# Sandwich kernel on one core: the last batch's output product on f32 operands, the feed-forward part of batch 6 behind it, own buffers for the closing chain, z in 4 KB pieces

## The chip, the cores and the metric

The kernel runs on one core of a Trainium2 chip. The metric is device time in microseconds; the run's time is that of the one core. Five engines work from queues of their own, each in order, and wait for one another by semaphores: TensorE (PE), VectorE (DVE), ScalarE (ACT), GpSimd (POOL) and SyncE (SP), which here only issues DMA transfers.

## The reference, cut to what matters

```python
# x: (8, 512, 128); 16 heads of 64; Wq, Wk, Wv, Wg: (128, 1024); Wo: (1024, 128)
n = layernorm(x)
q, k = elu(n @ Wq) + 1, elu(n @ Wk) + 1;  v = n @ Wv;  g = sigmoid(n @ Wg + bg)     # split in heads
kv = sum_n k[n] v[n]^T;  ksum = sum_n k[n]
z = 1 / max(q . ksum, 1e-6)
out = (q * 64**-0.5) @ kv * z * g
x1 = x + layernorm(out @ Wo)
m = layernorm(x1);  prev = m shifted by one token, 0 in front
xr = mu_r * m + (1 - mu_r) * prev;  xk = mu_k * m + (1 - mu_k) * prev
y = x1 + layernorm(sigmoid(xr @ W_r.T) * (relu(xk @ W_k.T) ** 2 @ W_v.T))
```

All in f32, with eight batches of 512 tokens.

## The kernel before, in words

The eight batches go one behind the other, B = 8, C = 128 channels on the partitions or 128 tokens on them, NT = 4 token tiles, NC = NK = 8 column chunks of 512. A product of the attention part is made exact enough by splitting both operands in a high and a low part (`split_matmul`, L276): three matmuls, high by high, high by low and low by high (lines 278, 279, 280). The high part is a rounding on ACT (`round_k` L798, `round_o` L831), the low part the remainder on POOL (`rest_k` L1629 writes `k_lo`, `rest_o` L1635 writes `o_lo`). Small products and transposes run on plain f32.

For one batch b, on PE: `transpose_x`, `project_k` 0 to 7 (each followed by `exp_k` on ACT and `elu_k` on DVE), `add_ktx` 0 to 7 (sum of k times x), `ktv` (times Wv), `project_q` 0 to 7 (`exp_q`, `elu_q`), `project_g` 0 to 7 (`tanh_g` on ACT), `denominators` (q by ksum, L416), four `numerators` (L428), each for two chunks, and `project_out` 0 to 7 (L456), which sums the eight chunks of gated output by Wo in one bank. On DVE: `take_den` and `reciprocals` give 1 / denominator, SP writes it to `z_all` in DRAM and reads it back spread over 64 partitions a head (`spread_z`, L237); `gate_numerator` (L1244) multiplies by the gate, `gate_z` (L1250) by z. The feed-forward part of a batch, `tail_attn`, `residual1`, `moments_x1`, `norm_x1`, `tail_x2`, `shift_k`, `shift_r`, `tail_k`, `tail_r`, `tail_v`, `mix`, `moments_mix`, `norm3`, `residual2`, runs one to two batches later between the products of others. `rsqrt_attn`, `rsqrt_x1` and `rsqrt_mix` on POOL (L1590) give the root of each of its three layer norms.

A projection takes one of two banks in turn, and so waits for the chunk two before it:

```python
need(pe, k_ready, b, NK, i - 1)          # project_k, i >= 2: elu_k(b, i - 2) is done
need(pe, gn_ready, b, NC, 2 * p - 2)     # numerators p of the last batch
```

The order of the work is written out by hand, an engine at a time: `first` (batch 0), `body` (batch b's attention, b - 1's output product, b - 2's feed-forward part; run for b = 1 to 6, of which 2 to 5 stand in a loop) and `final` (batch 7, and what is left of 5 and 6). PE's are at L535, L579 and L638, ACT's at L923, L969 and L1028, DVE's at L1387, L1428 and L1482, POOL's at L1679, L1696 and L1723. B - 1 = 7 is the last batch, B - 2 = 6 the one before.

Behind the last `project_out` stands the closing chain, the feed-forward part of batch 7 alone, in two halves of 256 tokens (h = 0, 1) so that engines overlap: `end_take_attn`, `end_attn`, `end_moments_attn`, `end_rsqrt_attn`, `end_residual1`, `end_moments_x1`, `end_rsqrt_x1`, `end_norm_x1`, `end_x2`, `end_prev_k` and `end_prev_r`, `end_shift_k` and `end_shift_r`, `end_k`, `end_r`, `end_relu`, `end_kact`, `end_v`, `end_take_r`, `end_mix`, `end_moments_mix`, `end_rsqrt_mix`, `end_centre_mix`, `end_residual2`, and the store. It uses the buffers of the batches before (`tail`, `mix_t`, `stats3` and others) and waits in each first half until they are free. In it PE runs fourteen filler matmuls on zeros (`warm_end`, L336), whose result nobody reads.

`spread_z` before (`recip` holds the reciprocals, four token tiles 32 rows apart):

```python
for t in range(NT):
    sp.dma_start(z_all[:, P * t:P * t + P], recip[DW * t:DW * t + H, :]).then_inc(z_out, 16)
need(sp, z_out, b, 16 * NT, 16 * NT)
for i in range(QUADS):
    for s in range(2):
        sp.dma_start(z[D * s:D * s + D, 2 * i:2 * i + 2, :],
                     z_all.rearrange("(c s) n -> s c n", s=2)[s:s + 1, 2 * i:2 * i + 2, :]
                     .to_broadcast([D, 2, T])).then_inc(z_in[i], 16)
```

## Time and profile before

| what | value |
|---|---|
| median of three runs | 364.27 us (363.2 to 367.45) |
| the profiled execution | 360.85 us |
| its span, first to last instruction | 359.0 us |
| busy in the span: PE, DVE, ACT, POOL | 339.1, 287.4, 268.8, 241.8 us |
| mean granted clock of PE | 0.990 of 2.4 GHz |
| DMA | 26.79 MB, mean 75 GB/s |

The profile is one execution, read as a timeline: each row is an instruction or some merged ones of an engine, with its start in the span, its length, its source line, and in brackets the idle time of the engine just before it and what ended that. Matmuls are pipelined: a row shows the time from start to modelled end, and the next one starts earlier. "PEld" is the load of stationary operands, "PEclk" the clock that PE was granted, 1.00 for the higher of its two levels (2.4 GHz) and 0.50 for the lower (1.2 GHz); a stretch with both has a value in between. "Busy" of a stretch says nothing of the pace in it.

### The profile page before, as it was taken

To read this page: it belongs to the slowest core of one execution; us is meant where nothing else is said; L and a number is where in the kernel's file an instruction comes from. 1 tells how busy PE (TensorE), PEld (TensorE's weight loads), DVE (VectorE), ACT (ScalarE), POOL (GpSimd) and SP (SyncE) were. 2 spreads that over 40 slices of the span, in tenths; PEclk is the share of its full clock that TensorE was granted. 3 is DMA by queue.
4 is the path that set the end of the run, shared out by engine and by line. 5 is a ranking of instruction groups with operands and counts; after the bars stand their busy time and mean duration, and the time that the engine had idled before them with its cause. 6 is when DMAs were issued, how large, how long until landed. Compare 5 with 4: busy or idle time off the path is not lost. (4 is left out here: it accounts for less than half of the span.)

```text
span 359.0 us, 7656 instructions
## 1 busy us (share of the span) xinstructions
PE 339.1 (94%) x2271; PEld 243.0 (68%) x2271; DVE 287.4 (80%) x691; ACT 268.8 (75%) x476; POOL 241.8 (67%) x252
## 2 busy tenths in 40 slices
PE   5999999999999999999999999999999989997753
PEld 4776667775888578875788477865788458754533
DVE  5877399769987899869887899779986898579665
ACT  6976786668976898679876898679868897658322
POOL 2481469926976678946976677856975479826833
PEclk9999999999999999999999999999999999999996
DMA  7500190009300580009200670019100750066001
GB/s 259 144 3 1 46 231 22 1 6 222 73 0 3 124 204 0 3 18 229 79 0 0 146 179 0 0 42 238 47 3 4 171 123 4 2 160 136 3 1 58
DMA packets 26752, 26.79 MB, mean 75 GB/s; under 512 B 3553, under 2 KB 18017, under 8 KB 26722
## 3 DMA queue, kind: packets, MB, share of 16 engines
q1 hardware_dynamic: 26048, 26.03, 30.1%
q10 hardware_dynamic: 674, 0.40, 0.4%
q8 instruction: 14, 0.23, 0.3%
q14 instruction: 16, 0.13, 0.1%
HBM read 24.06 MB, written 2.36 MB: 74 GB/s over the span
## 5 line engine op out<-in xcount | busy, mean ns | idle before, releaser
L1632 POOL TENSOR_TENSOR k_lo<-k,k_hi 128x512 fp32r<-128x512 f32 x64 | 88.0, 1399 | 28.1 <-ACT k_hi L801 27.9
L1638 POOL TENSOR_TENSOR o_lo<-gate_out,o_hi 128x512 fp32r<-128x512 f32 x64 | 86.3, 1377 | 13.0 <-ACT o_hi L834 13.0
L809 ACT ACTIVATE e<-bank,minus 128x512 f32<-128x512 f32 x64 | 43.5, 686 | 22.7 <-PE bank L280 21.8
L1253 DVE TENSOR_TENSOR gate_out<-gate_out,z 128x512 f32<-128x512 f32 x64 | 54.5, 888 | 0.5 <-DMA z<-z_all 0.2
L278 PE MATMUL bank<-xt_hi,whi 128*128 128x512 f32 x128 | 53.7, 419 | 0.0
L1215 DVE SCALAR_TENSOR_TENSOR q<-e,bank 128x512 f32<-128x512 f32 x64 | 43.5, 682 | 12.5 <-ACT e L809 11.7
L820 ACT ACTIVATE gate_out<-bank,bias 128x512 f32<-128x512 f32 x64 | 42.1, 689 | 13.9 <-PE bank L280 13.5
L280 PE MATMUL bank<-xt_hi,wlo 128*128 128x512 f32 x128 | 50.7, 396 | 0.0
L279 PE MATMUL bank<-xt_lo,whi 128*128 128x512 f32 x128 | 50.6, 396 | 0.0
L795 ACT ACTIVATE e<-bank,minus 128x512 f32<-128x512 f32 x64 | 42.3, 684 | 8.7 <-PE bank L280 8.5
L1209 DVE SCALAR_TENSOR_TENSOR k<-e,bank 128x512 f32<-128x512 f32 x64 | 42.6, 684 | 3.5 <-ACT e L795 3.0
L834 ACT ACTIVATE o_hi<-gate_out 128x512 fp32r<-128x512 f32 x64 | 38.4, 625 | 8.8 <-DVE gate_out L1253 6.0
L1247 DVE SCALAR_TENSOR_TENSOR gate_out<-gate_out,bank 128x512 f32<-128x512 f32 x64 | 40.8, 678 | 1.7 <-PE bank L451 1.7
L801 ACT ACTIVATE k_hi<-k 128x512 fp32r<-128x512 f32 x64 | 37.6, 625 | 1.1
L451 PE MATMUL bank<-q,kv 64*64 64x512 f32 x256 | 33.0, 608 | 0.0
L1594 POOL TENSOR_TENSOR rstd<-var_eps,power 128x4 f32<-128x4 f32 x28 | 28.8, 1030 | 2.2
L278 PE MATMUL bank<-o_hi,whi_o 128*128 128x512 f32 x64 | 29.2, 457 | 0.8 <-POOL o_lo L1638 0.8
L278 PEld LDWEIGHTS bank<-xt_hi,whi 128*128 128x128 f32 x128 | 24.1, 188 | 8.7 <-issue 1.8
L278 PE MATMUL bank<-whi,xt_hi 128*128 128x512 f32 x64 | 29.0, 453 | 0.4 <-DVE k L1209 0.4
L1592 POOL TENSOR_TENSOR var_eps<-mv,eps 128x4 f32<-128x4 f32 x28 | 5.6, 199 | 33.3 <-DVE mv L1135 33.3
L280 PEld LDWEIGHTS bank<-xt_hi,wlo 128*128 128x128 f32 x128 | 24.0, 188 | 5.7
L278 PEld LDWEIGHTS bank<-whi,xt_hi 128*128 128x128 f32 x64 | 12.0, 187 | 23.1 <-DVE k L1209 15.1
(124 smaller groups left out, 688.4 us busy)
## 6 DMA issues: line engine op xcount, KB each, us to landing
z<-z_all SPq DMA_DIRECT2D x64, 256.0 KB, 5.4
x_res<-in_L_attn_x_dram SPq DMA_DIRECT2D x8, 256.0 KB, 7.1
x_in<-in_L_attn_x_dram SPq DMA_DIRECT2D x7, 256.0 KB, 6.9
out_dram<-y_out SPq DMA_DIRECT2D x6, 256.0 KB, 6.9
tail<-in_L_attn_Wk_dram SPq DMA_DIRECT2D x1, 512.0 KB, 4.8
tail<-in_L_attn_Wq_dram SPq DMA_DIRECT2D x1, 512.0 KB, 5.8
tail<-in_L_attn_Wg_dram SPq DMA_DIRECT2D x1, 512.0 KB, 6.6
tail<-in_L_attn_Wv_dram SPq DMA_DIRECT2D x1, 512.0 KB, 7.4
```

What stands on the lines that cost most here:

```text
L278: pe.matmul(dst, s_hi, m_hi, start=start, stop=False)
L279: pe.matmul(dst, s_hi, m_lo, start=False, stop=False)
L280: return pe.matmul(dst, s_lo, m_hi, start=False, stop=stop)
L795: act.activation(e[:, i % RING, :], kbank(b, i)[:, :], ACT.Exp, bias=minus1[:, 0:1]).then_inc(ek_ready, 1)
L809: act.activation(e[:, c % RING, :], ybank[c % 2][:, :], ACT.Exp, bias=minus1[:, 0:1]).then_inc(eq_ready, 1)
L820: act.activation(th[:, c, :], gbank[c][:, :], ACT.Tanh, bias=bias[:, c:c + 1], scale=0.5).then_inc(th_ready, 1)
L1209: dve.scalar_tensor_tensor(k[:, i % RING, :], e[:, i % RING, :], 1.0, kbank(b, i)[:, :], ALU.min, ALU.max).then_inc(k_ready, 1)
L1215: dve.scalar_tensor_tensor(q[:, c, :], e[:, c % RING, :], 1.0, ybank[c % 2][:, :], ALU.min, ALU.max).then_inc(q_ready, 1)
L1247: dve.scalar_tensor_tensor(th[:, c, :], th[:, c, :], 1.0, banks[c % 2][:, :], ALU.add, ALU.mult).then_inc(gn_ready, 1)
L1253: dve.tensor_tensor(o[:, c, :], th[:, c, :], z[:, c, :], ALU.mult).then_inc(o_ready, 1)
L1632: pool.tensor_tensor(k_lo[:, i % RING, :], k[:, i % RING, :], k_hi[:, i % RING, :].bitcast(F32), ALU.subtract).then_inc(klo_ready, 1)
L1638: pool.tensor_tensor(o_lo[:, c % RING, :], o[:, c, :], o_hi[:, c % RING, :].bitcast(F32), ALU.subtract).then_inc(olo_ready, 1)
```

## The change

The output product of the last batch gets a form of its own, `end_project_out`: one f32 matmul a chunk, with the gated output `o` and the centred f32 weights `wo_f` as they are. `wo_f` therefore has a buffer of its own (it lay in `th`). `round_o(B - 1, c)` and `rest_o(B - 1, c)` are gone. The odd chunks' multiplication by z goes to POOL (`end_gate_z`); DVE keeps the even ones. `tail_k`, `tail_r` and `tail_v` of batch B - 2 stand behind the last output chunk, between the steps of the closing chain, and with them `shift_r`, `shift_k`, `take_k`, `square_k`, `take_r`, `mix`, `moments_mix`, `rsqrt_mix` and `norm3` of that batch in the other queues. `warm_end` is no longer called. The closing chain has buffers of its own, in `z` and `e`, which are free by then, and small tiles for its third layer norm; `end_zero` clears the first column of its two shifted tiles, and the waits for the old buffers are gone. The rows of `z_all` are sorted so that two chunks of one half are neighbours: the reciprocals are written by one transfer in place of four, and each of the eight that spread z copies a piece of 4 KB to 64 partitions in place of two of 2 KB. `first`, `body` and `final` of all queues but SP's are written in another order; `project_g` 1 and 2 of a batch move into the next body, behind `denominators`. `numerators`, their waits and the arithmetic of the batches are as before.

```diff
-        z_all = nc.dram_tensor("z_all", (H, T), F32).ap()
+        z_all = nc.dram_tensor("z_all", (DW, T), F32).ap()
...
-        wo_f = th[:, NC - 2:NC, :].rearrange("p s n -> p (s n)")
+        wo_f = sb("wo_f", [P, HD])[:, :]
...
-        last_x1, last_y = x_res[1], x2n
+        last_x1 = x_res[1]
+        last_at, last_xr, last_xk, last_rt, last_pk, last_pr = (z[:, n, :] for n in range(6))
+        last_x2n = last_y = z[:, 6, :].rearrange("p (t c) -> p t c", c=C)
+        last_relu, last_kact, last_mixt = (e[:, n, :] for n in range(3))
+        last_mixc = e[:, 3, :].rearrange("p (t c) -> p t c", c=C)
+        stats4, mv4, rstd4 = sb("stats4", [P, NT, 6]), sb("mv4", [P, NT, 2]), sb("rstd4", [P, NT])
+        var_eps4 = sb("var_eps4", [P, NT])
...
-                for t in range(NT):
-                    sp.dma_start(z_all[:, P * t:P * t + P], recip[DW * t:DW * t + H, :]).then_inc(z_out, 16)
-                need(sp, z_out, b, 16 * NT, 16 * NT)
+                sp.dma_start(z_all.rearrange("h (t n) -> t h n", t=NT), recip[:, :]).then_inc(z_out, 16)
+                need(sp, z_out, b, 16, 16)
                 for i in range(QUADS):
                     for s in range(2):
-                        sp.dma_start(z[D * s:D * s + D, 2 * i:2 * i + 2, :],
-                                     z_all.rearrange("(c s) n -> s c n", s=2)[s:s + 1, 2 * i:2 * i + 2, :]
-                                     .to_broadcast([D, 2, T])).then_inc(z_in[i], 16)
+                        sp.dma_start(z[D * s:D * s + D, 2 * i:2 * i + 2, :].rearrange("p c n -> p (c n)"),
+                                     z_all[0:H, :].rearrange("(s c) n -> s (c n)", s=2)[s:s + 1, 2 * T * i:2 * T * (i + 1)]
+                                     .to_broadcast([D, 2 * T])).then_inc(z_in[i], 16)
...
+            def end_project_out(c):
+
+                if c == 0:
+                    pe.wait_ge(x1_ready, NT * (B - 1))
+                    pe.wait_ge(wo_cent, 2)
+                if c % 2:
+                    pe.wait_ge(last["o"], c // 2 + 1)
+                else:
+                    pe.wait_ge(o_ready, NC * (B - 1) + c // 2 + 1)
+                pe.matmul(dbank[:, :], wo_f[:, P * c:P * c + P], o[:, c, :],
+                          start=c == 0, stop=c == NC - 1).then_inc(o_used, 1)
...
                 if h == 0:
-                    act.wait_ge(xk_ready, B - 1)
-                    act.wait_ge(xr_ready, B - 1)
+                    act.wait_ge(last["zero"], 1)
...
-                round_o(b - 1, 0)
+                exp_k(b, 4)
                 round_k(b, 2)
-                exp_k(b, 4)
...
+            def end_zero():
+
+                dve.wait_ge(o_ready, NC * (B - 1) + NC // 2)
+                dve.wait_ge(last["o"], NC // 2)
+                dve.memset(last_pk[:, 0:1], 0.0)
+                dve.memset(last_pr[:, 0:1], 0.0).then_inc(last["zero"], 1)
...
+            def end_gate_z(c):
+                pool.wait_ge(gn_ready, NC * (B - 1) + c + 1)
+                pool.wait_ge(z_in[c // 2], 32 * B)
+                pool.tensor_tensor(o[:, c, :], th[:, c, :], z[:, c, :], ALU.mult).then_inc(last["o"], 1)
```

DVE's queue in `final`, from the last numerators' pairs on, is `gate_numerator` 2 and 3 behind `residual1` and `moments_x1` of B - 2, then `gate_z` 0, 2, 4 and 6 between `gate_numerator` 4 to 7, `shift_r` and `shift_k` of B - 2, and the closing chain, in which `mix` and `moments_mix` of B - 2 stand behind `end_residual1(1)`.

Three places show the new order. First PE's queue from the last output chunk to the end. Of before; `o_hi`, `o_lo`, `whi_o` and `wlo_o` are the split operands of the output product, `calm` the zeros of the fillers, `cst` the identity for transposes, `tail` the shared buffers, `wm_t` the three small weights:

```order
L280 MATMUL bank6<-o_hi,wlo_o 128x512
L505 MATMUL bank0<-cst,tail 128x128 x2
L505 MATMUL bank1<-cst,tail 128x128 x2
L330 MATMUL bank5<-calm 128x512 x14
L505 MATMUL bank2<-cst,tail 128x128 x2
L505 MATMUL bank3<-cst,tail 128x128 x2
L509 MATMUL bank4<-tail,wm_t 128x256
L509 MATMUL bank5<-tail,wm_t 128x256
L491 MATMUL bank6<-wm_t,tail 128x128 x2
L491 MATMUL bank1<-wm_t,k_act 128x128 x2
L491 MATMUL bank0<-wm_t,tail 128x128 x2
L491 MATMUL bank2<-wm_t,k_act 128x128 x2
```

And now, where `gate_out` is `o`, and `z` and `e` hold the chain's own buffers:

```order
L485 MATMUL bank6<-gate_out,wo_f 128x512 x2
L290 MATMUL bank7<-cst,tail 128x128 x4
L485 MATMUL bank6<-gate_out,wo_f 128x512 x6
L523 MATMUL bank0<-cst,z 128x128 x2
L504 MATMUL bank7<-tail,wm_t 128x512
L523 MATMUL bank1<-cst,z 128x128 x2
L509 MATMUL bank7<-wm_t,tail 128x128 x4
L509 MATMUL bank7<-wm_t,k_act 128x128 x4
L523 MATMUL bank2<-cst,z 128x128 x2
L523 MATMUL bank3<-cst,z 128x128 x2
L527 MATMUL bank4<-z,wm_t 128x256
L509 MATMUL bank6<-wm_t,z 128x128 x2
```

The split products and the fillers are gone, and three products of batch 6 (on bank7: `tail_k`, then `tail_r`, then `tail_v`) stand between and behind the halves of the first transposes.

Second, PE's queue in the last batch at `project_k` 4. Of before, from there to `tail_x2(B - 3)` (bank7 from `tail`):

```order
L278 MATMUL bank0<-whi,xt_hi1 128x512
L279 MATMUL bank0<-wlo,xt_hi1 128x512
L280 MATMUL bank0<-whi,xt_lo1 128x512
L451 MATMUL bank6<-q,kv 64x512 x2
L451 MATMUL bank7<-q,kv 64x512 x2
L278 MATMUL bank1<-whi,xt_hi1 128x512
L279 MATMUL bank1<-wlo,xt_hi1 128x512
L280 MATMUL bank1<-whi,xt_lo1 128x512
L278 MATMUL bank4<-k_hi,xn_hi 128x512
L279 MATMUL bank4<-k_lo,xn_hi 128x512
L280 MATMUL bank4<-k_hi,xn_lo 128x512
L284 MATMUL bank7<-cst,tail 128x128 x4
```

And now, from `numerators` 3 (bank6 and bank7 from `q` and `kv`) on:

```order
L457 MATMUL bank6<-q,kv 64x512 x2
L457 MATMUL bank7<-q,kv 64x512 x2
L284 MATMUL bank0<-whi,xt_hi1 128x512
L285 MATMUL bank0<-wlo,xt_hi1 128x512
L286 MATMUL bank0<-whi,xt_lo1 128x512
L284 MATMUL bank1<-whi,xt_hi1 128x512
L285 MATMUL bank1<-wlo,xt_hi1 128x512
L286 MATMUL bank1<-whi,xt_lo1 128x512
L284 MATMUL bank0<-whi,xt_hi1 128x512
L285 MATMUL bank0<-wlo,xt_hi1 128x512
L286 MATMUL bank0<-whi,xt_lo1 128x512
L284 MATMUL bank1<-whi,xt_hi1 128x512
```

`project_k` 4 to 7 follow one another on bank0 and bank1, with nothing between them.

Third, ACT's queue in a body (the one for batch 6), from `exp_k` 0 and 1 on; `e` is written by the exponentials, `k_hi` by the roundings of k, `o_hi` by those of o, `tail` here by `norm_x1`. Of before:

```order
L795 ACTIVATE e<-bank,minus 128x512 x2
L801 ACTIVATE k_hi<-k 128x512 x2
L795 ACTIVATE e<-bank,minus 128x512 x2
L871 ACTIVATE tail<-x_res,nmr,rstd 128x128 x4
L834 ACTIVATE o_hi<-gate_out 128x512
L801 ACTIVATE k_hi<-k 128x512
L795 ACTIVATE e<-bank,minus 128x512 x2
L801 ACTIVATE k_hi<-k 128x512 x2
```

And now:

```order
L812 ACTIVATE e<-bank,minus 128x512 x2
L818 ACTIVATE k_hi<-k 128x512 x2
L812 ACTIVATE e<-bank,minus 128x512 x2
L886 ACTIVATE tail<-x_res,nmr,rstd 128x128 x4
L812 ACTIVATE e<-bank,minus 128x512
L818 ACTIVATE k_hi<-k 128x512
L812 ACTIVATE e<-bank,minus 128x512
L818 ACTIVATE k_hi<-k 128x512 x2
```

The rounding of o is gone from here, and `exp_k` 4 stands ahead of `round_k` 2.

## Rows read from the trace of the kernel before

**Rows 1.** Windows: us, busy us (instructions) of each engine, PEclk, DMA share, GB/s
```profile
150.00:195.00 45.00, 45.00 (x352) 33.49 (x354) 36.94 (x99) 37.15 (x69) 31.56 (x35) 1.00 0.28 65
...
340.00:350.00 10.00, 6.04 (x25) 4.09 (x24) 6.60 (x28) 2.27 (x5) 3.54 (x8) 0.92 0.00 1
```

**Rows 2.** PE's timeline: start, us, engine, line, operation, out<-in, count [idle <-releaser]
```profile
295.22 1.02 PE L486 MATMUL bank<-tail,wm_t 128*128 128x512 f32 x2
...
296.31 0.39 PE L279 MATMUL bank<-xt_lo,whi 128*128 128x512 f32 x1
296.54 0.39 PE L280 MATMUL bank<-xt_hi,wlo 128*128 128x512 f32 x1
```

**Rows 3.** PE's timeline in the last batch: rows behind an idle, last chunk
```profile
315.36 0.66 PE L284 MATMUL bank<-cst,tail 128*128 128x128 f32 x4 [0.69 <-ACT tail L839]
...
325.32 0.66 PE L284 MATMUL bank<-cst,tail 128*128 128x128 f32 x4 [1.61 <-ACT tail L871]
...
329.23 1.10 PE L486 MATMUL bank<-tail,wm_t 128*128 128x512 f32 x2 [0.48 <-DVE tail L1284]
...
333.62 1.13 PE L491 MATMUL bank<-wm_t,k_act 128*128 128x128 f32 x8 [1.00 <-ACT tail L856]
...
337.03 0.48 PE L278 MATMUL bank<-o_hi,whi_o 128*128 128x512 f32 x1 [0.19 <-POOL o_lo L1638]
...
338.27 0.47 PE L278 MATMUL bank<-o_hi,whi_o 128*128 128x512 f32 x1 [0.30 <-POOL o_lo L1638]
...
338.82 0.39 PE L280 MATMUL bank<-o_hi,wlo_o 128*128 128x512 f32 x1
```

**Rows 4.** DVE's timeline: `mix` and moments of batch 6, and the closing chain
```profile
335.66 0.67 DVE L1291 SCALAR_TENSOR_TENSOR mix_t<-tail,bank 128x512 f32<-128x512 f32 x1
...
337.39 0.38 DVE L1135 BATCH_NORM_AGGREGATE mv<-stats 128x2 f32<-128x6 f32 x4 [0.15 <-DVE stats L1131]
...
343.80 0.58 DVE L1313 SCALAR_TENSOR_TENSOR x_res<-bank,rstd,x_res 128x128 f32<-128x128 f32 x2
...
345.56 0.58 DVE L1328 TENSOR_SCALAR tail<-x_res,mv,rstd 128x128 f32<-128x128 f32 x2
346.74 0.60 DVE L1328 TENSOR_SCALAR tail<-x_res,mv,rstd 128x128 f32<-128x128 f32 x2 [0.60 <-POOL rstd L1662]
...
355.58 1.15 DVE L1383 SCALAR_TENSOR_TENSOR tail<-mix_c,rstd,x_res 128x128 f32<-128x128 f32 x4
```

**Rows 5.** The page's costliest groups: count | busy, mean ns | idle, releaser
```profile
L1253 DVE TENSOR_TENSOR gate_out<-gate_out,z 128x512 f32<-128x512 f32 x64 | 54.5, 888 | 0.5 <-DMA z<-z_all 0.2
```

**Rows 6.** ScalarE's timeline in a body, behind `norm_x1` and `round_o`
```profile
127.67 0.61 ACT L801 ACTIVATE k_hi<-k 128x512 fp32r<-128x512 f32 x1
128.19 1.25 ACT L795 ACTIVATE e<-bank,minus 128x512 f32<-128x512 f32 x2
```

**Rows 7.** POOL's timeline: k_lo in a body; o_lo and `rsqrt_mix` at the end
```profile
128.44 8.45 POOL L1632 TENSOR_TENSOR k_lo<-k,k_hi 128x512 fp32r<-128x512 f32 x6 [1.94 <-ACT k_hi L801]
...
332.22 5.90 POOL L1638 TENSOR_TENSOR o_lo<-gate_out,o_hi 128x512 fp32r<-128x512 f32 x4 [0.45 <-ACT o_hi L834]
338.09 0.19 POOL L1592 TENSOR_TENSOR var_eps<-mv,eps 128x4 f32<-128x4 f32 x1
...
339.68 0.20 POOL L1600 TENSOR_TENSOR nmr<-neg_mean,rstd 128x4 f32<-128x4 f32 x1
```

**Rows 8.** PE's timeline: `add_ktx` 6 in a body; two waits of `final`
```profile
135.75 0.40 PE L278 MATMUL bank<-k_hi,xn_hi 128*128 128x512 f32 x1
...
287.94 0.51 PE L278 MATMUL bank<-whi,xt_hi 128*128 128x512 f32 x1 [0.41 <-DVE k L1209]
...
290.43 0.63 PE L284 MATMUL bank<-cst,tail 128*128 128x128 f32 x4 [0.81 <-DVE gate_out L1247]
```

**Rows 9.** A window in the closing chain, columns as in rows 1
```profile
348.00:350.00 2.00, 1.55 (x3) 1.00 (x4) 1.47 (x4) 1.13 (x3) 0.00 (x0) 0.58 0.00 0
```

**Rows 10.** PE's timeline: the closing chain's k products, both halves
```profile
348.45 2.24 PE L509 MATMUL bank<-tail,wm_t 128*128 128x256 f32 x4 [0.61 <-DVE tail L1337]
```

More of the change, by code:

```diff
@@ L532, in end_v @@
                     pe.wait_ge(last["xr"], 1)
-                token_product(last_v[h], 2, k_act, range(NT)[tiles(h)]).then_inc(last["mv"], 1)
+                token_product(last_v[h], 2, last_kact, range(NT)[tiles(h)]).then_inc(last["mv"], 1)
             def first():
                 warm_start()
+                transpose_x0(0)
                 centre("k", 0)
+                centre("k", 1)
                 transpose_x0(1)
-                transpose_x0(0)
-                centre("k", 1)
                 centre("q", 0)
@@ L560, in first @@
                 project_q(0, 0, 1)
+                transpose_wm()
+                add_ktx(0, 3)
+                project_q(0, 0, 2)
+                project_q(0, 0, 3)
                 add_ktx(0, 4)
                 add_ktx(0, 5)
-                project_q(0, 0, 2)
-                project_q(0, 0, 3)
-                add_ktx(0, 6)
                 project_q(0, 0, 4)
                 project_q(0, 0, 5)
-                transpose_wm()
+                add_ktx(0, 6)
                 add_ktx(0, 7)
@@ L1554, in final @@
                 end_residual1(1)
+                mix(B - 2)
+                moments_mix(B - 2)
+                end_norm_x1(0)
                 end_moments_x1(1)
-                end_norm_x1(0)
+                end_zero()
                 end_norm_x1(1)
                 end_shift_k(0)
+                end_shift_r(0)
                 end_shift_k(1)
-                end_shift_r(0)
+                end_kact(0)
                 end_shift_r(1)
-                end_kact(0)
+                end_mix(0)
                 end_kact(1)
-                end_mix(0)
                 end_moments_mix(0)
@@ L1757, in final @@
                 end_rsqrt_x1(0)
+                rsqrt_mix(B - 2)
                 end_rsqrt_x1(1)
```

388 lines of the change are left out of this document (174 added, 214 removed).

## Prediction

> **What bounds the kernel now.** I read the stretches first, for every engine's busy time: between 150 and 195 us TensorE (PE) is busy for all 45.00 us at clock 1.00, and between 340 and 350 us for only 6.04 [rows 1]. So the middle is a queue of matmuls, one behind the other, and an edit there changes the time only if it adds or removes PE work or makes PE wait. The end is a chain of small steps through all engines. The second view, PE's timeline, gives the pace: a 128x512 matmul on split operands starts 0.23 to 0.235 us behind the one before, so a product of three costs 0.705. A plain f32 product of that size, which the trace shows as two records, and one split matmul behind it take 295.22 to 296.31 = 1.09, so the f32 product alone costs 0.855 [rows 2]. The third is PE's idle time in the last batch: 0.69, 1.61, 0.48, 1.00, 0.19 and 0.30 us, 4.27 in all, for another engine to prepare an operand [rows 3]. Such an idle is counted from the shown end of the matmul in front, 0.40 behind its start, where a busy PE starts the next after 0.235; so each costs 0.16 more, 5.2 in all. The last output chunk ends at 338.82 + 0.39 = 339.21. I call that point t0. The fourth view is VectorE's (DVE's) timeline behind it: the closing chain runs to 355.58 + 1.15 = 356.73, 17.5 us [rows 4]; a store and the end of the program take 2.3 more.
>
> All sums are made against the profiled execution, 360.85 us with its 359.0 of span. The three timed runs have a median of 364.27 (363.2 to 367.45); I add the same difference to it. A measurement of this kernel can tell about 1%, 3.6 us, from no change.
>
> **The change, part by part, in the order of the program.**
>
> *Start, +0.3 (-0.5 to +1.0).* PE has the same products in another order. DVE now takes the statistics of the second half of the first batch behind the first half's normalisation, some 0.7 us (for four tiles a product with its moments runs from 335.66 to 337.77, 2.1 us, of which 0.67 is the product [rows 4]; half of the rest). PE's two centring products of 0.855 stand between the two halves' transposes and cover nearly all of that chain. What is left I put at 0.2, and 0.1 for a wait that the reordered tail of the first batch may add. There is no row for either.
>
> *The six bodies, +0.5 (0 to +2.7).* The moved `denominators`, `project_g` and `tail_attn` are the same PE work, and the single store of the reciprocals in place of four, like the 4 KB pieces of z, only makes z earlier: DVE waited for z 0.2 us in all 64 multiplications [rows 5], so I cost it at nothing. If the transfers came out slower, the first to wait would be the last batch's multiplications, where those 0.2 us were; what covers them now is the issue that comes earlier by the three stores. One edit works against PE. ScalarE now does `exp_k(b, 4)` ahead of `round_k(b, 2)`. Before, the rounding stood at 127.67 and the exponential at 128.19, when PE had delivered it [rows 6]; now the rounding waits behind it until about 128.25, and the run of six k_lo on GpSimd (POOL), which began at 128.44 and took 8.45 (1.41 each), begins some 0.45 later [rows 7]. PE takes the fifth of them at 135.75 [rows 8]; before it was done at 128.44 + 5 x 1.41 = 135.5, a margin of 0.25. So between 0 and 0.45 us a body is lost. I take 0.08, near the lower end, since the rows of before show no wait of PE for k_lo at all.
>
> *The last batch up to its denominators, +0.6 (-1.0 to +2.5).* Two waits go, 0.41 and 0.81 [rows 8] and twice 0.16, together 1.5: the second was for `tail_x2(B - 3)`, which now stands four products later. New ones come. `project_k` 4 to 7 stand in one piece: number 6 needs `elu_k` 4, which needs the exponential of number 4, 0.16 + 0.67 + 0.67 and 0.1 of signals = 1.6 us behind its end (two exponentials take 1.25 together [rows 6], and DVE's step on the same tile is as long), and one product of 0.7 lies between; three roundings that now stand ahead of the exponential push it by 0.4. That is 1.3. Six `gate_z` in one piece (mean 888 ns [rows 5], less while POOL rests) stand before `elu_k` 6, for which `project_q` 0 waits: 0.6. `add_ktx` 7 right in front of `ktv`: 0.2. New 2.1, gone 1.5.
>
> *From the denominators to t0, -5.6 (-6.5 to -4.0).* The last batch's output product takes `o` and the centred f32 `Wo` directly. Eight roundings on ScalarE and eight remainders on POOL go, and with them two of the six waits, those for `o_lo`; the other four were for steps of batch B - 2 that now stand later in PE's queue. All six: -5.2. Four multiplications by z move to POOL and are done while PE is behind: the eighth is due at about 331, and PE comes to it at about 333. Eight f32 products for 24 split ones: 8 x (0.855 - 0.705) = +1.2. `tail_k`, `tail_r` and `tail_v` of batch B - 2 leave this stretch: 0.855 + 0.8 + 0.8 = -2.5. One wait is new: `numerators` 3 needs `gate_numerator` 3, and DVE does that behind two others (1.3), `residual1` (1.1), the moments (1.4) and 1.3 for its own pair = 5.1 from the first numerators on, while PE has three products and two numerators, 4.2: +0.9. Behind it in PE's queue stand `project_g` 7 and the eight output products, so all of the end waits with it.
>
> *The closing chain, +2.2 (+0.8 to +4.5).* What left the stretch above comes back here. `tail_k` between the two halves of the transposes delays the second half by 0.3, which a wait for POOL hides. `mix` and the moments of B - 2 (2.1 us [rows 4]) now stand behind `end_residual1(1)`, which ended at 344.38, t0 + 5.2. So `end_norm_x1(0)` starts at t0 + 7.3 instead of 345.56, t0 + 6.35. On POOL `rsqrt_mix(B - 2)` (338.09 to 339.88, 1.8 us [rows 7]) stands between the two halves of `end_rsqrt_x1` and cannot start before those moments: t0 + 7.4 to 9.2, then 1.0 for the second half's root. `end_norm_x1(1)` ends at t0 + 10.8; before it ended at 347.34, t0 + 8.1. From there the first half's work, already under way, gives 0.8 back: 2.7 - 0.8 = +1.9. The own buffers of the chain remove waits that had long been met, so I cost them at nothing.
>
> The fourteen filler matmuls go too. Before, the granted clock was 0.92 over the stretch from 340 to 350 us [rows 1] and 0.58 from 348 to 350 [rows 9], in a chain that keeps PE busy for 6.04 of 10 us; the four records of the first k products took 2.24 us there [rows 10], against some 1.0 if 0.855 is halved for their 256 columns and the usual tail added, twice. Now PE has `tail_r` and `tail_v` until about t0 + 5, and then two gaps of 2.5 us. I take +0.3, between nothing and 1.8. The Trainium skill (TensorE: Matmul & The Clock Gate, What's actually happening) says that the throttled clock is the default and that activity releases it. By that rule taking fillers out speaks against this change, and the trace agrees as far as the fall at 348 goes; with the whole chain at the lower level the sum would be 1.2 worse.
>
> **The sum.** 0.3 + 0.5 + 0.6 - 5.6 + 2.2 = -2.0: 358.9 for the profiled execution, 362.3 on the median.
>
> **The rivals.**
> - *The new waits don't come.* ScalarE and DVE run far enough ahead, so that bodies and start cost nothing, the last batch gains 0.8 before its denominators and 6.2 behind them, and the closing chain costs 1.2: -5.8, 358.5. For it: every one of the new waits hangs on margins of under 1 us. Against it: `project_k` 4 to 7 back to back cannot be without a wait of 0.9.
> - *The clock stays down from t0 + 5 on.* PE's products of the closing chain all run at the lower level: -2.0 + 1.2 = -0.8, 363.5. For it: the fall that before shows at 348 [rows 9]. Against it: half of the old chain ran so too.
> - *Slower: POOL's k_lo set the pace of the bodies.* Place: the six k_lo of each body. If the full 0.45 us passes through to PE and each k_lo takes 1.48, as the o_lo did beside DVE's multiplications (5.90 for four [rows 7]), a body loses 0.45 + 6 x 0.07 = 0.87, all six 5.2 in place of 0.5: +2.7, 367.0. It decides from 0.4 us a body on; there the gain is gone. Against it: no wait of PE for k_lo in before.
> - *The z pieces of 4 KB are no faster.* Then that part doesn't do what it says, and the time is the forecast's, since z isn't waited for.
>
> **How the numbers follow.** Forecast, with z faster or not, 0.45; no new waits 0.28; clock 0.15; slower 0.12. The likeliest's own range, half of the bounds of its terms on each side, is 359.5 to 365.5. The range that should hold 8 in 10 reaches to the first rival's 358.5 and half way to the slower one's bounds, 366.3. Faster by over 1% means 360.6 or less: the first rival and a little of the forecast, 0.32. Slower by over 1% means 367.9 or more: 0.09, for the slower rival stands at 367.0 and its upper part above. Within 1%: 0.59.
>
> **What would show it.** Right: the wait rows of PE behind `gate_out` and `tail` in the last batch gone, the last output chunk's end 4 us earlier, the span from there to the last DVE row 19 to 20 us, an idle of about 1 us ahead of `project_k` 6, and `k_lo` as a releaser of PE for a few tenths. Wrong: bodies longer by more than 0.3 us each, any wait for z in the last batch, t0 later than 337, or a closing chain under 18 us.

## The result, and the profile after

| what | before | after |
|---|---|---|
| median of four runs each | 363.74 us (363.09 to 367.45) | 359.13 us (358.58 to 360.07) |
| ratio, 95% interval | | 0.9875 (0.9836 to 0.9913) |
| profiled execution, span | 360.85, 359.0 us | 358.58, 356.8 us |
| PE, DVE, ACT, POOL busy | 339.1, 287.4, 268.8, 241.8 us | 337.2, 285.3, 264.6, 240.4 us |

The change is worth 1.25%, 4.6 us between the medians, and 2.3 us between the two profiled executions. The forecast was 362.3 with a range of 358.5 to 366.3: the time lies inside, near its lower end, and the sign is right; it falls among the cases of over 1% that had a chance of 0.32, as far as the interval tells. The two differences, 4.6 and 2.3, are the point of this case: the traces follow the forecast to within about 0.5 us in each term, the medians don't.

PE's timeline shows the denominators of batch 0, 6 and 7. Of before:

```profile
35.84 1.95 PE L423 MATMUL bank<-q,ksum_w 128*32 128x128 f32 x64
...
273.30 1.96 PE L423 MATMUL bank<-q,ksum_w 128*32 128x128 f32 x64
...
311.82 1.96 PE L423 MATMUL bank<-q,ksum_w 128*32 128x128 f32 x64
```

And of after:

```profile
34.37 1.96 PE L429 MATMUL bank<-q,ksum_w 128*32 128x128 f32 x64
...
271.53 1.95 PE L429 MATMUL bank<-q,ksum_w 128*32 128x128 f32 x64
...
312.31 1.95 PE L429 MATMUL bank<-q,ksum_w 128*32 128x128 f32 x64
```

With these and t0 (339.21 before, 334.64 after) the two traces compare stretch by stretch. Products that the change only carried across a mark are taken out: `project_g` 1 and 2 (1.41), `tail_attn` (0.42), an output product (0.705).

| stretch | before | after | like for like | forecast |
|---|---|---|---|---|
| start to the first denominators | 35.84 | 34.37 | -0.1 | +0.3 |
| first to seventh (six bodies) | 237.46 | 237.16 | +0.1 | +0.5 |
| seventh to last denominators | 38.52 | 40.78 | +1.1 | +0.6 |
| last denominators to t0 | 27.39 | 22.33 | -5.8 | -5.6 |
| t0 to the end of the span | 19.8 | 22.2 | +2.4 | +2.2 |
| sum | 359.0 | 356.8 | -2.2 | -2.0 |

The rows behind the last three lines, in PE's timeline of after (before's are [rows 3, 8]):

```profile
289.75 0.50 PE L284 MATMUL bank<-whi,xt_hi 128*128 128x512 f32 x1 [1.28 <-DVE k L1211]
...
295.17 0.50 PE L284 MATMUL bank<-xt_hi,whi 128*128 128x512 f32 x1 [0.58 <-DVE k L1211]
...
310.03 1.46 PE L393 MATMUL bank<-wv_aug,ktx 128*64 128x66 f32 x32
...
325.35 1.09 PE L457 MATMUL bank<-q,kv 64*64 64x512 f32 x8 [0.88 <-DVE gate_out L1249]
...
329.32 5.32 PE L485 MATMUL bank<-gate_out,wo_f 128*128 128x512 f32 x12
335.11 0.44 PE L523 MATMUL bank<-cst,z 128*128 128x128 f32 x2 [0.47 <-ACT z L900]
...
342.86 0.69 PE L523 MATMUL bank<-cst,z 128*128 128x128 f32 x2 [2.70 <-DVE z L1335]
345.82 0.69 PE L523 MATMUL bank<-cst,z 128*128 128x128 f32 x2 [2.27 <-DVE z L1335]
```

All six waits of [rows 3] are gone. In their place stand the three that were forecast, for `project_k` 6 (1.28, forecast 1.3), `project_q` 0 (0.58, 0.6) and `numerators` 3 (0.88, 0.9). Behind t0, beside the closing chain, batch 6's products wait again, 0.47 ahead of `tail_r` and 0.78 ahead of `tail_v`. Six output products in a row take 5.32. The closing chain in DVE's timeline of after, which answers to [rows 4]:

```profile
340.20 0.69 DVE L1293 SCALAR_TENSOR_TENSOR mix_t<-tail,bank 128x512 f32<-128x512 f32 x1 [0.41 <-PE bank L509]
340.92 0.87 DVE L1133 BATCH_NORM_STATS2 stats<-mix_t 128x6 f32<-128x128 f32 x4
341.94 0.38 DVE L1137 BATCH_NORM_AGGREGATE mv<-stats 128x2 f32<-128x6 f32 x4
342.23 0.57 DVE L1335 TENSOR_SCALAR z<-x_res,mv,rstd 128x128 f32<-128x128 f32 x2
...
345.16 0.60 DVE L1335 TENSOR_SCALAR z<-x_res,mv,rstd 128x128 f32<-128x128 f32 x2 [1.55 <-POOL rstd L1660]
...
353.32 1.16 DVE L1379 SCALAR_TENSOR_TENSOR z<-e,rstd,x_res 128x128 f32<-128x128 f32 x4
```

`end_norm_x1(0)` starts at t0 + 7.6 (forecast 7.3), the second half's ends at t0 + 11.1 (10.8). The stretches (columns as in [rows 1]) show the middle as full as before, and the closing chain at a lower clock, 0.66 for 0.92. The second window begins 0.8 behind t0 in before and 5.4 behind it here; counted from t0, the clock is 0.76 for 0.91 from 5 to 10 us behind it, and 0.56 for 0.75 from 10 to 15.

```profile
150.00:195.00 45.00, 45.00 (x359) 32.89 (x358) 37.16 (x96) 35.54 (x66) 32.04 (x34) 1.00 0.26 66
340.00:350.00 10.00, 5.03 (x22) 3.88 (x20) 5.93 (x25) 4.63 (x11) 4.12 (x8) 0.66 0.01 2
```

The page's group for z, whose row before ended in "0.5 <-DMA z<-z_all 0.2" [rows 5], names no wait any more (its mean is longer, 933 ns for 888):

```profile
L1255 DVE TENSOR_TENSOR gate_out<-gate_out,z 128x512 f32<-128x512 f32 x60 | 54.6, 933 | 0.0
```

### The profile page after: what moved, and what is told of

The parts are those of the page before. It is cut to its first block and busy times, and to the rows that moved or that the text cites. A ratio compares the mean times of both kernels' runs of the same rounds, so it can differ in the third digit from the quotient of the medians.

```text
span 356.8 us, 7547 instructions
## 1 busy us (share of the span) xinstructions
PE 337.2 (95%) x2249; PEld 238.2 (67%) x2249; DVE 285.3 (80%) x689; ACT 264.6 (74%) x468; POOL 240.4 (67%) x248
## 5 line engine op out<-in xcount | busy, mean ns | idle before, releaser
L1631 POOL TENSOR_TENSOR o_lo<-gate_out,o_hi 128x512 fp32r<-128x512 f32 x56 | 79.0, 1443 | 1.4 <-ACT o_hi L849 1.4
L826 ACT ACTIVATE e<-bank,minus 128x512 f32<-128x512 f32 x64 | 43.5, 689 | 22.2 <-PE bank L286 18.1
L835 ACT ACTIVATE gate_out<-bank,bias 128x512 f32<-128x512 f32 x64 | 43.9, 688 | 17.8 <-PE bank L286 17.4
L284 PE MATMUL bank<-xt_hi,whi 128*128 128x512 f32 x128 | 55.4, 433 | 0.7 <-DVE k L1211 0.6
L812 ACT ACTIVATE e<-bank,minus 128x512 f32<-128x512 f32 x64 | 42.9, 686 | 11.5 <-PE bank L286 10.8
L849 ACT ACTIVATE o_hi<-gate_out 128x512 fp32r<-128x512 f32 x56 | 33.2, 629 | 4.9 <-DVE gate_out L1255 4.6
L285 PEld LDWEIGHTS bank<-xt_lo,whi 128*128 128x128 f32 x128 | 24.2, 189 | 5.3 <-issue 0.7
```

The costliest lines, as they stand in the source:

```text
L284: pe.matmul(dst, s_hi, m_hi, start=start, stop=False)
L285: pe.matmul(dst, s_hi, m_lo, start=False, stop=False)
L812: act.activation(e[:, i % RING, :], kbank(b, i)[:, :], ACT.Exp, bias=minus1[:, 0:1]).then_inc(ek_ready, 1)
L826: act.activation(e[:, c % RING, :], ybank[c % 2][:, :], ACT.Exp, bias=minus1[:, 0:1]).then_inc(eq_ready, 1)
L835: act.activation(th[:, c, :], gbank[c][:, :], ACT.Tanh, bias=bias[:, c:c + 1], scale=0.5).then_inc(th_ready, 1)
L1631: pool.tensor_tensor(o_lo[:, c % RING, :], o[:, c, :], o_hi[:, c % RING, :].bitcast(F32), ALU.subtract).then_inc(olo_ready, 1)
```

## The experiments

The theory: the terms of the forecast, as the traces have them. Its rival, from the second experiment on: the transfers of z, costed at nothing, make the rest of the difference between the medians. Traces are compared with the changed kernel's first trace. The ratios are to runs of the kernel before on the same chip; times of different experiments may come from different chips.

**The kernel before, once more** (no edit).

> The kernel before, profiled once more, with nothing changed. The forecast added to the profiled execution the 3.4 us by which the timed median stood above it. If the profiled execution (360.85) was just a fast one, this one comes out near the timed 363 to 364, and the excess shows in a lower granted clock in the closing chain (its share: up to 1.5 us) or as waits of PE for o_lo in the bodies (0.3 to 0.5 us a body, up to 3 us in all). If profiled executions are always faster than timed ones, it comes out within 0.5 of 360.85 again.

Measured: 364.57, span 362.8, 3.8 us above the first trace. By the same marks: 0.9 at the start, 1.7 in the bodies, 0.3 in the last batch, 0.85 in the closing chain (clock 0.50 from 10 to 15 us behind t0, for 0.75). So waits and the clock both, but the largest part is one that the first trace hardly shows. PE's, DVE's and POOL's timelines of this execution, and behind them DVE's row of the first trace for the same place:

```profile
36.77 1.96 PE L423 MATMUL bank<-q,ksum_w 128*32 128x128 f32 x64
...
252.06 0.51 PE L278 MATMUL bank<-whi,xt_hi 128*128 128x512 f32 x1 [1.52 <-DVE k L1209]
```

```profile
249.02 2.39 DVE L1253 TENSOR_TENSOR gate_out<-gate_out,z 128x512 f32<-128x512 f32 x2 [0.69 <-DMA z<-z_all]
```

```profile
249.06 3.49 POOL L1632 TENSOR_TENSOR k_lo<-k,k_hi 128x512 fp32r<-128x512 f32 x2 [1.96 <-ACT k_hi L801]
```

```profile
246.10 2.67 DVE L1253 TENSOR_TENSOR gate_out<-gate_out,z 128x512 f32<-128x512 f32 x4
```

In the body of batch 6 DVE waits 0.69 for the third chunk of z; `elu_k` stands behind that `gate_z`, and PE idles 1.52 for `k`: first to seventh denominators take 239.17 in place of 237.46. The wait more than doubles on its way, since the two multiplications behind it now run beside POOL's `k_lo` and take 2.39, where four took 2.67 in the first trace. No `o_lo` wait grew. And 360.85 was a rare execution: none of the 53 timed runs of before, on all chips, was under 362.88 (median 366.15, up to 368.63). The chip of that first execution is not on record.

**z as before in the changed kernel, and z as changed in the kernel before.**

```diff
-  sp.dma_start(z_all.rearrange("h (t n) -> t h n", t=NT), recip[:, :]).then_inc(z_out, 16)
+  for t in range(NT):
+      sp.dma_start(z_all[:, P * t:P * t + P], recip[DW * t:DW * t + H, :]).then_inc(z_out, 16)
...
```

(and the eight reads and the order of the heads as before; the second kernel has the opposite edit.)

> The changed kernel with the transfers of z as before: four stores of the reciprocals, pieces of 2 KB, rows of z_all in the old order. Theory of the forecast (z is not waited for, its part is worth nothing): the time stays within 0.5 of the changed kernel's, 359.1 timed, with the same spread (358.6 to 360.1). Rival, from the second profile of before, where VectorE waited 1.2 us for z and PE then 2.2 us for k: the margin of z is a few tenths, executions differ in it, and the timed median rises by 1 to 3 us with a spread of 3 us or more, while single executions without a wait stay at 359.

> The kernel before with the changed transfers of z alone: one store of the reciprocals, 4 KB pieces, rows of z_all sorted. Theory of the forecast: no change against before (ratio 1.00). Rival (margin of z): all executions come out like the quick profiled one of before, 360.5 to 361.5, in place of a median of 363.7 to 366; spread under 1.5 us; no wait of VectorE for z in its trace. Between: half of that, if the fast store helps and the order of gate_z before needs more.

Measured: z as before makes the changed kernel 360.41 (359.63 to 360.72); the changed kernel itself had 359.13, and 358.86 (358.10 to 360.02) on a later chip. z as changed makes the kernel before faster by itself: 362.88 (362.23 to 365.10) against 366.70, ratio 0.9914 (0.9879 to 0.9949); nine of its ten runs are under 364, three of the thirteen without it. So z is worth something in the kernel before. In the changed kernel the times alone don't settle it: they come from different chips, and the ratios to before, 0.9849 (0.9776 to 0.9922) with the old z, 0.9875 and 0.9804 with the new, overlap. The rival's spreads were missed too: 1.1 us in place of 3 or more in the first kernel, 2.9 in place of 1.5 at most in the second, whose median lies above the 360.5 to 361.5 that it named. The stretch from the first to the seventh denominators tells it without the timer: ten traces of the changed kernel's bodies with the new z (the changed kernel twice, eight experiments) give 236.97 to 237.16; the one with the old z gives 238.01, and its DVE timeline has the wait, in the same body, so there the old z costs 0.9:

```profile
244.93 1.40 DVE L1255 TENSOR_TENSOR gate_out<-gate_out,z 128x512 f32<-128x512 f32 x1 [0.53 <-DMA z<-z_all]
```

The bodies of before give 237.46 and 239.17 with the old z, 237.45 with the new one (which still waits 0.77 for z in the last batch). SP's timeline of that body shows what differs. The changed kernel with the old z (the reciprocals are done at 236.09):

```profile
236.12 2.73 SPq L248 DMA_DIRECT2D z_all<-recip  x4
239.88 5.15 SPq L252 DMA_DIRECT2D z<-z_all  x8
```

And the changed kernel itself (done at 236.42):

```profile
236.45 0.59 SPq L248 DMA_DIRECT2D z_all<-recip  x1
238.96 4.97 SPq L252 DMA_DIRECT2D z<-z_all  x8
```

From the reciprocals to the first read it is 3.79 with four stores and 2.54 with one. In the body that begins the reads at 159 us the same step takes 2.8 and 2.65, so the one store saves 0.15 there. It saves 0.23 to 0.26 for four other batches, nothing for the last, and 1.24 and 1.25 in the bodies of batches 1 and 6, where the four took 2.69 and 2.73 in place of 1.74; why they did there stays open. In the two traces of before they took 1.73 in the body of batch 6, and there the eight reads were slow to issue, 6.01 and 6.19 for 5.15; with the new z in the kernel before it was 5.83. So the two kernels don't lose the time at the same step. A read lands no faster: 5.8 us from issue in the median with the old pieces, 5.9 with the new. So pieces of 4 KB are not faster, as the fourth rival had it, and z is worth something all the same. The two halves of the edit, one store and larger pieces, were not tried apart.

**The output product on split operands again.**

```diff
-  end_project_out(c)                 # PE, c = 0 to 7
+  project_out(B - 1, c)
-  end_gate_z(c)                      # POOL, odd c
+  rest_o(B - 1, c)                   # POOL, all c; ACT: round_o(B - 1, c); DVE: gate_z for all c
```

> The changed kernel with the last batch's output product as before: split operands, eight roundings on ScalarE, eight remainders on POOL, all eight z multiplications on DVE. Theory of the forecast: PE's own work falls by 8 x 0.15 = 1.2 us, but the remainders of 1.45 us each stand one behind the other on POOL from 326.2 on, so the last ends at 337.8 or later; the last output chunk ends at 338.5 to 339 in place of 334.64, and the run is 3.5 to 4.5 us longer than the changed kernel's 358.58. Rival: the operands come early enough, since batch 6's products are gone from here, and the run is 1.2 us shorter.

Measured: 368.36, ratio 1.0095 (1.0055 to 1.0134), span 366.3; t0 at 343.94, 9.3 later. The direction is the theory's, the size twice that. POOL's timeline:

```profile
328.92 4.70 POOL L1642 TENSOR_TENSOR o_lo<-gate_out,o_hi 128x512 fp32r<-128x512 f32 x3 [2.86 <-ACT o_hi L849]
336.63 6.22 POOL L1642 TENSOR_TENSOR o_lo<-gate_out,o_hi 128x512 fp32r<-128x512 f32 x5 [3.01 <-ACT o_hi L849]
```

POOL is not busy from 326.1 on but waits 2.86 for the first rounding (behind `norm_x1` and `tanh_g` 7 on ACT), and 3.01 again, since the later roundings stood behind `take_prev_k` and `take_prev_r`, which wait for PE's `tail_x2`, which stands behind two output products that wait for `o_lo`. PE waited 7.0 for `o_lo` in all. Behind these waits its granted clock fell, to 0.50 from 332 to 334 and to 0.59 and 0.56 from 338 to 342; how much of the 9.3 that is was not separated. The f32 product costs 0.15 a chunk more on PE and takes two engines out of the loop. Another order of ACT's roundings was not tried, so what the split product costs at its best is not shown.

**Batch 6's three products ahead of the last output chunk again.**

```diff
+  tail_k(B - 2)                      # PE: behind end_project_out(5)
+  tail_r(B - 2); tail_v(B - 2)       # behind end_project_out(6)
...
+  mix(B - 2); moments_mix(B - 2)     # DVE: ahead of end_moments_attn(0)
```

> The changed kernel with the three products of batch 6's feed-forward part, its mix, moments and root ahead of the last output chunk again; all else as changed. Theory of the forecast: the end of the last output chunk moves back by the products' 2.5 us, to 337.1 (up to 0.5 more for a wait among them), and the closing chain gets 1.9 us shorter; net +0.6 (0 to +1.5) against 358.58. Rival: the move itself is where the gain is, since PE waits inside the output chunks for these steps as before (1.0 and 0.48 in the rows of before): net +2 to +3. Second rival: the products fit into gaps of PE, and the net is -1.9.

Measured: 362.24, ratio 0.9913 (0.9882 to 0.9944); span 360.2, 3.4 longer than the changed kernel's. t0 moves by 4.0 and the closing chain gives back 0.6, not 1.9. It is the first rival's case, and more than its 2 to 3 us. DVE's and PE's timelines:

```profile
337.82 0.69 DVE L1293 SCALAR_TENSOR_TENSOR mix_t<-tail,bank 128x512 f32<-128x512 f32 x1 [5.03 <-PE bank L509]
```

```profile
336.65 1.13 PE L509 MATMUL bank<-wm_t,k_act 128*128 128x128 f32 x8 [0.78 <-ACT tail L871]
337.62 1.02 PE L485 MATMUL bank<-gate_out,wo_f 128*128 128x512 f32 x2
```

```profile
342.86 0.61 DVE L1322 SCALAR_TENSOR_TENSOR x_res<-bank,rstd,x_res 128x128 f32<-128x128 f32 x2 [1.36 <-POOL rstd L1660]
```

From `tail_x2` to `mix` runs a chain over PE, ACT and DVE that is not done before 338.5. Ahead of t0 its three products and a wait of 0.78 stand in front of the last output chunk, and its mix and moments hold DVE's first moments of the closing chain until 339.86. What the closing chain loses most by is batch 6's root on POOL, from 340.02 to 341.82: the chain's own first root stands behind it, and DVE waits 1.36 for that. So `end_norm_x1(0)` starts at 345.89, t0 + 7.3, hardly earlier than the changed kernel's t0 + 7.6. Behind t0 the products run beside that chain, in gaps of PE.

**mix and moments of batch 6 later.**

```diff
   end_residual1(1)
-  mix(B - 2)
-  moments_mix(B - 2)
   end_norm_x1(0)
   end_moments_x1(1)
   end_zero()
+  mix(B - 2)
   end_norm_x1(1)
   end_shift_k(0)
   end_shift_r(0)
+  moments_mix(B - 2)
```

> The changed kernel with mix of batch 6 behind end_zero, its moments behind the first half's shifts, its root behind end_rsqrt_x1(1), its normalisation at the end of ScalarE's queue. Theory of the forecast (mix and moments of batch 6 ahead of end_norm_x1(0) cost 1.9 us of the closing chain): the first half's transposes start 6.4 us behind the last output chunk in place of 8.2, and the end comes 1.0 to 2.0 us earlier (span 354.8 to 355.8). Rival: what is pushed back ends last instead (moments, normalisation, residual and store of batch 6), and the gain is under 0.5.

Measured: 358.01 (357.88 to 358.63), ratio 0.9785 (0.9713 to 0.9858); span 356.2. `end_norm_x1(0)` starts at 340.34, t0 + 5.8 in place of 7.6: the theory's 1.9, within 0.1. But from t0 to the end it is 21.7 in place of 22.2 to 22.6 (five traces with the closing chain as changed): 0.5 to 0.9, between theory and rival. POOL's timeline:

```profile
350.88 1.26 POOL L1649 TENSOR_TENSOR y_out<-n,x_res 128x512 f32<-128x512 f32 x1 [0.25 <-ACT n L893]
352.10 0.20 POOL L1658 TENSOR_TENSOR var_eps<-mv,eps 128x2 f32<-128x2 f32 x1
352.38 0.81 POOL L1660 TENSOR_TENSOR rstd<-var_eps,power 128x2 f32<-128x2 f32 x1
```

The residual of batch 6 stands ahead of the last root and takes 1.0 back: the moments that the root needs were there at 351.06.

**Fillers again.**

```diff
   tail_v(B - 2)
+  warm(10, last_k[1])
   end_x2(0)
+  warm(8, last_k[1])
   end_x2(1)
```

> The changed kernel with filler matmuls again: ten behind tail_v of batch 6 (the gap before the first half's transposes, 2.7 us) and eight between the two halves' transposes (2.27 us). Theory of the clock: the granted clock from 345 to 350 us, 0.59 in the changed kernel, goes back to 1.0; the products of the closing chain, 1.13 for two 256-column records each, halve, and the end comes 0.5 to 1.0 us earlier (357.6 to 358.1). Rival: the chain is set by DVE, ScalarE and POOL, and the time stays within 0.2 of 358.58; if the fillers push the transposes, up to 0.5 later.

Measured: 358.41 (357.31 to 358.89), ratio 0.9803 (0.9740 to 0.9866). Its trace started 1.0 late, so the stretch counts: t0 to the end 21.5 in place of 22.2 to 22.6. The window from 345 to 350, first of the changed kernel, then with fillers:

```profile
345.00:350.00 5.00, 4.18 (x18) 3.59 (x18) 2.84 (x8) 3.29 (x9) 1.40 (x2) 0.59 0.00 0
```

```profile
345.00:350.00 5.00, 3.79 (x21) 2.71 (x21) 2.60 (x7) 4.15 (x11) 2.32 (x4) 1.00 0.01 2
```

The clock goes from 0.59 to 1.00, also when the second window is moved by the 1.0, a pair of 256-column products from 1.13 to 0.70, and 0.7 to 1.1 comes back. The timed median alone, 358.41, would not tell it from the rival's 358.58.

**add_ktx 0 and 1 between project_k 5 and 6.**

```diff
   project_k(B - 1, 1, 5)
+  add_ktx(B - 1, 0)
+  add_ktx(B - 1, 1)
   project_k(B - 1, 1, 6)
...
+  elu_k(B - 1, 6); elu_k(B - 1, 7)   # DVE: behind gate_z(B - 2, 1), the other four gate_z behind them
```

> The changed kernel with add_ktx 0 and 1 of the last batch between project_k 5 and 6, and elu_k 6 and 7 ahead of four of the six gate_z. Theory of the forecast (project_k 6 waits 1.3 for elu_k 4, project_q 0 waits 0.6 behind the gate_z): both waits go, and the last batch's denominators start 1.5 to 2.2 us earlier (312.3 to 310.1 or 310.8), the run gains as much. Rival: they come back as waits for q's roundings on ScalarE or for o_lo on POOL further down, and denominators start less than 0.5 earlier.

Measured: 361.32 (360.15 to 362.24), slower than the changed kernel; seventh to last denominators 43.32 in place of 40.78. Both waits went, and larger ones came, in PE's timeline, in which the next rows are slow too:

```profile
297.08 0.47 PE L284 MATMUL bank<-k_hi,xn_hi 128*128 128x512 f32 x1 [1.77 <-POOL k_lo L1625]
...
298.95 1.43 PE L504 MATMUL bank<-tail,wm_t 128*128 128x512 f32 x2 [0.94 <-DVE tail L1286]
...
301.03 0.63 PE L286 MATMUL bank<-xt_hi,wlo 128*128 128x512 f32 x1
...
302.74 1.18 PE L509 MATMUL bank<-wm_t,tail 128*128 128x128 f32 x8
```

The same products in the changed kernel:

```profile
297.37 1.02 PE L504 MATMUL bank<-tail,wm_t 128*128 128x512 f32 x2
...
299.62 1.05 PE L509 MATMUL bank<-wm_t,tail 128*128 128x128 f32 x8
```

PE ran ahead of ACT, whose fifth rounding of k came at 294.55, in the order of its queue. The new waits, 1.77 and 0.94, are 0.85 longer than the two that went, 1.28 and 0.58. That is a third of the 2.54 lost. The larger part is the clock: behind the two waits it was 0.70 from 300 to 305 (1.00 in the changed kernel), and from `tail_k` to `tail_r` of batch 5 the same eight records took 3.79 in place of 2.25, 1.54 more. So the rival holds as to the waits, which came back further down; that this order is so much slower is mostly what the fall of the clock behind them cost.

**The changed kernel again, and all that helped in one kernel**: later mix, with batch 6's normalisation ahead of `end_take_r(1)` and its residual ahead of both last roots; three and seven fillers; and `project_g` 7 ahead of `numerators` 3.

```diff
+  project_g(B - 1, 1, 7)
   numerators(B - 1, 3, abank)
-  project_g(B - 1, 1, 7)
```

> The changed kernel once more, unchanged, on the same chip as the next kernel. If the waits for z are what spreads the kernel before, this one keeps its narrow spread (under 2 us), its trace shows no wait of VectorE for z, and the stretch from the first to the seventh denominators is 237.1 to 237.2 us as in every trace of this order of z; what differs is the start (first denominators at 34.1 to 35.5) and the clock of the closing chain. Rival: a spread of 4 us as before.

> The changed kernel with mix, moments and root of batch 6 later as in the run with these moved, but its normalisation ahead of end_take_r(1) and its residual ahead of end_rsqrt_mix(0); three and seven fillers in the gaps before and between the second transposes; and project_g 7 ahead of numerators 3. Theory: the chain gives 1.6 (the part of the moved mix that the late residual took back), the clock 0.5 to 0.7, and project_g 7 covers the 0.88 wait of numerators 3, of which a later wait for POOL's gate_z takes 0.4 back: 355.5 to 356.5 against 358.58, under both kernels. Rival: the residual of batch 6 on POOL holds up the last root again, or the stores of the two batches meet, and it stays at 357.5 to 358.

Measured, on one chip: the changed kernel 358.86 (358.10 to 360.02), ratio 0.9804 (0.9757 to 0.9852), spread 1.9 and no wait for z, as expected, bodies 237.02, just under the 237.1 that was expected, start 35.50; all parts 356.69 (356.41 to 357.83), ratio 0.9763 (0.9725 to 0.9800), span 354.8, just above the 355.5 to 356.5 that was expected. These two are on one chip, and their ranges don't meet: 2.2 us. `numerators` 3 no longer waits, and the last denominators to t0 take 21.89, 0.44 less. The closing chain takes 20.9.

**Where batch 6's residual goes**: normalisation behind `end_take_r(1)`, residual behind or between the last two roots.

```diff
-  residual2(B - 2, 0)
   end_rsqrt_mix(0)
+  residual2(B - 2, 0)                # the second kernel; in the first one line further down
   end_rsqrt_mix(1)
```

> The run with all parts moved, with batch 6's normalisation behind end_take_r(1) and its residual on POOL behind both last roots. Theory (there the normalisation held end_take_r(1) up by 1.5 us, so that VectorE waited 0.79 for it, and the residual held up the roots by 0.7): the last roots end 1.0 us earlier, and the store of batch 6, some 0.5 us behind the last rows of batch 7, ends the program; 0.5 to 1.0 under the run with all parts (355.6 to 356.1 for an execution that starts alike). Rival: the store of 256 KB (2.3 us) now runs beside the last halves and ends 1 us later: no gain.

> The same with the residual of batch 6 between the two last roots. Theory: the second root waits for it until 350.2 and ends at 351.1, in place of 351.78; 0.5 to 0.7 under the run with all parts, and the store of batch 6 is out ahead of the last rows. Rival: as with the moved mix alone, the residual costs the second root 1 us, and the time is that of the run with all parts.

Measured: 357.31 (356.64 to 358.12), ratio 0.9752 (0.9678 to 0.9825), and 356.04 (355.91 to 357.07), ratio 0.9732 (0.9658 to 0.9805). From t0 to the end the first takes 21.1 (its trace began 1.2 late), the second 20.5. With the residual last there is no gain, as the rival said, but not by the store alone. SP's and ACT's issues in that kernel, and DVE's last row in it and in the second one:

```profile
351.99 1.91 SPq L276 DMA_DIRECT2D out_dram<-z  x2
353.11 0.42 ACTq L928 DMA_DIRECT2D out_dram<-y_out  x1
```

```profile
351.35 2.14 DVE L1384 SCALAR_TENSOR_TENSOR z<-e,rstd,x_res 128x128 f32<-128x128 f32 x4
```

```profile
350.73 1.17 DVE L1384 SCALAR_TENSOR_TENSOR z<-e,rstd,x_res 128x128 f32<-128x128 f32 x4
```

The residual runs on POOL from 351.76 to 353.07, beside DVE's last rows, which take 2.14 in place of 1.17; the last store of batch 7 goes out behind them, and SP's last wait, 2.0, is for that store. Batch 6's store, issued at 353.11, lands at about the same time. Between the roots it costs the second root nearly what was worked out and the store is out at 350.17. That kernel, the best here, has 3.1 us less than the changed one's 359.13, though measured on different chips. The interval of its ratio to before, 0.9658 to 0.9805, lies below the changed kernel's first, 0.9836 to 0.9913, and overlaps its second, 0.9757 to 0.9852; so how much it is below is not settled.

## Why the prediction was right, and where not

- *Last denominators to t0*: right (-5.8 for -5.6), with its parts: six waits gone, `numerators` 3 waiting 0.88, no wait for z on POOL.
- *Last batch up to the denominators*: +1.1 for +0.6. The two waits came where they were forecast, with idles of 1.28 and 0.58. But the 1.3 and 0.6 were reckoned as lost time, and by the prediction's own count an idle costs 0.16 more: 1.44 and 0.74, 0.28 too little. Under-sized too was the term "`add_ktx` 7 right in front of `ktv`: 0.2": `ktv` started 0.41 behind the matmul ahead of it, for 0.31, and took 1.46 for 1.16 (309.12 in before's timeline, below), for the second half's sums were copied while it ran. That is 0.40. And the waits do not stand alone, as moving `add_ktx` showed: remove them, and ACT and POOL put larger ones in their place.
- *Closing chain*: +2.4 for +2.2, by two terms that seem to be off in opposite ways. Taking mix and moments of batch 6 away from `end_norm_x1(0)` moved that step by 1.8, but the end by 0.5 to 0.9 only, where the term was 1.9; the residual took back 1.0 of it, so what the term is worth at the end was not measured by itself. Of the clock, "+0.3, between nothing and 1.8" was too little, since fillers give 0.7 or more back. The estimate of 1.0 for the k products' four records at the higher clock, behind the rival's 1.2, was too low: with fillers they take twice 0.70. The rule of the Trainium skill (TensorE: Matmul & The Clock Gate, What's actually happening) that was weighed there, that the throttled state is the default and activity releases it, agrees with the two windows of 0.59 and 1.00.
- *Bodies*: +0.1 for +0.5. The slower rival's `k_lo` did come later (the run of six starts at 128.97 for 128.44 in a body that is level to 0.1), and PE never waited for it. The run took 8.04 for 8.45, so its last one began at 135.2 for 135.1; each took 1.34, not the 1.48 that the rival feared. PE took the fifth at 135.69, for 135.75 before. That rival is out.
- *Start*: -0.1 for +0.3. It moves by more than that between executions of one kernel (below).
- *What failed*: two sentences. "I add the same difference to it" took the 3.4 us between the profiled execution and the median as a constant of the measurement. The changed kernel's median is only 0.55 above its own profiled execution, so that is 2.9 of the 3.2 us by which the forecast came out too long; the terms make 0.3. And "DVE waited for z 0.2 us in all 64 multiplications [rows 5], so I cost it at nothing" read one execution's wait as the margin. That 0.2 was a wait at all, in the busiest place, should have been read as a margin of zero. In the place of both: the new z is worth 0.86% (0.51 to 1.21, so 1.9 to 4.4 us) to the kernel before, about what the medians' 4.6 has over the traces' 2.2; in the changed kernel one trace puts it at 0.9.
- *What stays open*: why most runs of before are so much longer than its first trace. The second trace, of 364.57, has 1.7 of its 3.8 us in the bodies, by the wait for z, and the rest in the start and the closing chain. The upper runs have no trace. Of the 49 runs of before in the experiments, 33 took 365 us or more, and 23 of these have a mean granted clock of 0.982 to 0.985; the 16 shorter ones, and all ten with the new z, have 0.986 to 0.991. So a lower clock goes with the long runs and goes away with the new z. That waits for z bring it about, as waits did when `add_ktx` moved, is likely and not shown.
- *Luck*: the time lies in the range only because the range reached down to 358.5, and it did so for the rival in which the new waits don't come. They came. The terms' own errors, of up to 0.5 each way, cancel to -0.2. And against the eleven runs of before that went with the changed kernel's second measurement (median 366.13, for 358.86), the difference is 7.3 us, not 4.6. The "likeliest's own range" does not follow from its rule either: half of the terms' bounds gives 359.7 to 366.6, not 359.5 to 365.5.

The rows for `ktv` before and for `k_lo` after:

```profile
309.12 1.16 PE L387 MATMUL bank<-wv_aug,ktx 128*64 128x66 f32 x32
```

```profile
128.97 8.04 POOL L1625 TENSOR_TENSOR k_lo<-k,k_hi 128x512 fp32r<-128x512 f32 x6 [2.10 <-PE bank L286]
```

## What to carry to other kernels

One trace is one draw. A transfer that is waited for by only tenths of a microsecond is at its margin, and other executions may wait longer for it: shift its issue, and the gain can show in the median and not in the next trace. A wait in a queue of matmuls is worth removing only if the engine behind the released work has room; and look at the granted clock behind a new wait, which in one experiment cost more than the longer waits themselves. Work that is moved out of a busy stretch comes back where it stands, so look for the gap (here the wait for a root) into which it fits.
